# Scores of a cross attention as fp32 products in four 32-row groups instead of stacked bf16 parts

## What was changed

Queries and keys stay fp32 in SBUF as they leave the projection, 8 heads (128 channels) a tile. The 128 rows are four groups of 32, each with the channels of two heads. The keys are kept twice, once with the odd heads zeroed and once with the even ones (a copy scaled by a 0/1 column), so one product with 32 rows of queries as weights and 256 columns gives the scores of both heads. Group j writes PSUM bank j. A unit is 16 heads and fills four banks, the only score buffer; there are 5 units a group of batches, each engine's list is rewritten by units, and the jobs run about one group ahead. Splits, scratch, and their stores and loads are gone.

```diff
-OH = 8
-NO = NB * H // OH
+RG = 32
+NRG = P // RG
+UH = 16
+UNITS = [(0, 0), (1, 0), (2, None), (0, 1), (1, 1)]
+NU = len(UNITS)
...
-        s_ps = [banks(f"s_ps{i}", 2) for i in range(2)]
+        s_ps = banks("s_ps", NRG)
+        s_rows = s_ps[:, :].rearrange("p (j s a t) -> p j s a t", j=NRG, s=2, a=2)
+        s_heads = s_ps[:, :].rearrange("p (h t) -> p h t", h=UH)
...
-            def store_parts(g, n):
...
-            def load_pair(g, ahead, h):
...
-            def make_rest(g, n):
...
-            def make_third(g, n):
...
-            def round_second(g, m):
...
             # ACT, evacuate(g, job)
-                    m = SPLITS.index(job)
-                    r, w = split_shape(m)
-                        act.activation(whole[0:r, m % 2, 0:w], ps[0:r, 0:w], ACT.Copy)
-                    act.activation(parts[0:r, m % PR, 0, 0:w], ps[0:r, 0:w], ACT.Copy).then_inc(part1_made, 1)
+                elif kind == "q":
+                    after(act, s_filled, (g - 1) * NU + (4, 5, 3)[i])
+                    act.activation(q_T[i][:, :], ps[:, 0:(NB * S, NB * S, NB // 2 * S)[i]], ACT.Copy).then_inc(job_emptied, 1)
+                elif i < 2:
+                    after(act, s_filled, (g - 1) * NU + (4, 5)[i])
+                    act.activation(k_T[i][:, 0, :, :], tokens, ACT.Copy, scale=parity[:, 0:1])
+                    act.activation(k_T[i][:, 1, :, :], tokens, ACT.Copy, scale=parity[:, 1:2]).then_inc(job_emptied, 1)
+                elif i == 2:
+                    after(act, s_filled, (g - 1) * NU + 3)
+                    for a in range(2):
+                        for half in range(2):
+                            at = half * CT
+                            act.activation(k_T[2][at:at + CT, a, :, :], tokens[0:CT, 2 * half:2 * half + 2, :], ACT.Copy,
+                                           scale=parity[0:CT, a:a + 1])
...
             # DVE
+            def slot(g, n):
+                nxt, u = unit_of(g, n + 1)
+                if live(nxt, G):
+                    reduce_max(nxt, u)
+                    shift(nxt, u)
+                if live(g, G):
+                    sum_up(g, n)
+                    invert(g, n)
+                if n > 0 and live(g - 1, G):
+                    add_residual(g - 1, n - 1)
...
             # TensorE
-                after(pe, shifted, n - 1)
-                for i, (s, h) in enumerate(heads_of(o)):
-                    last = pe.matmul(s_ps[o % 2][:, i * T:(i + 1) * T], q_st[s // 2][:, h, s % 2, :],
-                                     k_st[s // 2][:, h, s % 2, :], start=True, stop=True)
+                after(pe, shifted, g * NU + u)
+                for s in range(2):
+                    b = s if pair is None else 2 * pair + s
+                    for j in range(NRG):
+                        rows = slice(j * RG, (j + 1) * RG)
+                        last = pe.matmul(s_rows[:, j, s, :, :], q_T[m][rows, b * S:(b + 1) * S], k_T[m][rows, :, b, :],
+                                         start=True, stop=True)
                 last.then_inc(s_filled, 1)
```

More of the change, by code:

```diff
@@ L66 @@
[L66 to L77, removed]
+LAST = [job for job in SEQ if job not in FIRST]
+RING = [("tr", 0, 0), ("tr", 0, 1), ("tr", 0, 2), ("y", 0, 0), ("tr", 0, 3),
[4 rows of a table added]
+LAST_SLOTS = 5
 def live(i, n):
     return not isinstance(i, int) or 0 <= i < n
-def shift_of(job):
-    return 1 if job in COPIES else 2
@@ L88, in jobs_of @@
[L88 to L117, removed]
@@ L120, in split_count, with job_count @@
[L120 to L141, removed]
+def job_count(g, job):
+    body = g - 1 if job in FIRST else g
+    if isinstance(body, int) and body == -1:
+        return FIRST.index(job) + 1
+    order = LAST if isinstance(body, int) and body == G - 1 else SEQ
+    return body * len(SEQ) + len(FIRST) + order.index(job) + 1
@@ L144, in xattn_kernel, with bank_of, unit_of, place_of @@
+def bank_of(g, job):
+    if isinstance(g, int) and (g == 0 and job in FIRST or g == G - 1 and job in LAST):
+        return (FIRST if job in FIRST else LAST).index(job) % 2
+    return SEQ.index(job) % 2
+def unit_of(g, n):
+    return (g + n // NU, n % NU) if n >= 0 else (g - 1, n + NU)
+def place_of(s, h):
+    m, j, ab = h // 8, h % 8 // 2, h % 2
+    if m < 2:
+        return PT_OF[m + 3 * (s // 2)], 4 * j + 2 * (s % 2) + ab
+    return PT_OF[2], 4 * (j + 2 * (s // 2)) + 2 * (s % 2) + ab
 def xattn_kernel(nc: bass.Bass, x, xT, cT, cT_small, wq, wk, wv, wko, wvo, wkt, wvt, wki, wvi, wo, bo, out):
@@ L182, in xattn_kernel @@
         small = sb("small", [P, MKV, NB, NSM])
+        c_few = sb("c_few", [P, CK, NB * B])
         ident = sb("ident", [P, P])
[L184 to L190, removed]
@@ L244, in xattn_kernel @@
         job_filled = sem("job_filled")
[L245 to L254, removed]
+        job_emptied = sem("job_emptied")
         v_spread = sem("v_spread")
@@ L281, in after, with groups, body @@
                 eng.wait_ge(s, value)
-        def groups(eng, slot):
-            def body(g):
-                for n in range(NO):
+        def groups(eng, slot, begun=0):
+            def body(g, at=0):
+                for n in range(at, NU):
                     slot(g, n)
-            body(0)
+            body(0, begun)
             with eng.Fori(1, G - 3) as g:
@@ L398, in _ @@
+            sp.dma_start(few_b, cT_small[1][:, 2:4, :]).then_inc(c_few_loaded, 16)
             load_c(0)
-            for which in range(2):
-                for s in LARGE:
-                    load_w(w0_raw if s == 0 else w3, s, which, w_kv_loaded)
+            for s in LARGE:
+                load_w(w0_raw if s == 0 else w3, s, 0, w_kv_loaded[0])
+            for i in range(len(SMALL)):
+                load_w(w_small[:, i, :, :], SMALL[i], 1, w_few_loaded[1])
+            for s in LARGE:
+                load_w(w0_raw if s == 0 else w3, s, 1, w_kv_loaded[1])
@@ L458, in _ @@
                 body(g)
-            finish(G, -2)
-            finish(G, -1)
+            for s in range(NB):
+                finish(G - 1, s)
             for i in range(2):
@@ new lines, in slot @@
+            def slot(g, n):
+                if live(g, G):
+                    scale(g, n)
+                if n == 0:
+                    if live(g - 1, G):
+                        oT_low(g - 1, 1)
+                    if live(g + 1, G) and not (isinstance(g, int) and g == 0):
+                        x_low(g + 1, 1)
+                        x_low(g + 1, 2)
+                if n == 1:
+                    if isinstance(g, int) and g == 0:
+                        pool.wait_ge(job_filled, job_count(0, ("kv", MKV - 1)))
+                        pool.wait_ge(w0_lo_made, MKV)
+                        pool.memset(v_flat, 0.0).then_inc(v_pad_cleared, 1)
+                    if live(g + 1, G):
+                        c_low(g + 1, 0)
+                        c_low(g + 1, 1)
+                if n == 2 and live(g - 1, G):
+                    oT_low(g - 1, 2)
+                    oT_low(g - 1, 3)
+                if n == 4:
+                    if live(g, G):
+                        oT_low(g, 0)
+                    if live(g + 2, G):
+                        x_low(g + 2, 0)
@@ new lines, in _ @@
+            act.wait_ge(pads_made, N_PADS)
+            act.wait_ge(parity_made, 2)
+            for i in range(3):
+                evacuate(0, ("q", i))
+            for k in range(CX):
+                x_high(1, k)
+            evacuate(0, ("kv", 0))
+            exponent(0, 0)
+            for i in range(2):
+                act.wait_ge(w_kv_loaded[i], 16 * 2)
+            for m in range(MKV):
+                act.activation(w0[0][:, :, m * P:(m + 1) * P], w0_raw[:, :, m * P:(m + 1) * P], ACT.Copy)\
+                   .then_inc(w0_hi_made, 1)
@@ new lines, in _ @@
+            evacuate(0, ("kv", 1))
+            evacuate(0, ("kv", 2))
+            act.wait_ge(w_o_loaded, 16 * 3)
+            act.activation(w_o[0][:, :, :], wo_raw[:, :, :], ACT.Copy).then_inc(wo_hi_made, 1)
+            def slot(g, n):
+                nxt, u = unit_of(g, n + 1)
+                if live(nxt, G):
+                    exponent(nxt, u)
+                if n == 0:
+                    if live(g + 1, G) and not (isinstance(g, int) and g == 0):
+                        x_high(g + 1, 1)
+                        x_high(g + 1, 2)
+                    if live(g, G):
+                        evacuate(g, ("kv", 3))
+                    copy_pT(g, n, 0)
+                    copy_pT(g, n, 1)
+                    if live(g, G):
+                        evacuate(g, ("kv", 4))
+                    copy_pT(g, n, 2)
+                    copy_pT(g, n, 3)
+                if n == 1:
+                    if live(g - 1, G):
+                        copy_oT(g - 1, n, 2)
+                        copy_oT(g - 1, n, 3)
+                    if live(g + 1, G):
+                        evacuate(g + 1, ("q", 0))
+                    copy_pT(g, n, 0)
+                    copy_pT(g, n, 1)
```

(246 more changed lines are left out.)

658 lines of the change are left out of this document (175 added, 483 removed), and 7 rows, old and new, of tables (PIECES, RING).

## What the kernel has to compute

```python
# x: 128 x 128 x 320, context: 128 x 128 x 512; 20 heads of 16 channels
q = heads(x @ to_q_w)
for seg in [0:77], [77:81], [81:85], [85:128]:      # each with its own key and value weights
    k, v = heads(ctx[:, seg] @ to_k_seg), heads(ctx[:, seg] @ to_v_seg)
    out += softmax(q @ k.T / 4) @ v                 # a softmax for each segment
result = merge(out) @ to_out_w + to_out_b + x       # all fp32
```

## Baseline

| | before |
|---|---|
| device time, median of 3 | 1624.01 us (1623.42 to 1624.97) |
| span of the profiled execution | 1623.1 us |
| TensorE products busy | 1573.5 us (97%) |
| TensorE weight loads busy | 1415.9 us (87%) |
| POOL busy | 1445.1 us (89%) |
| DVE busy | 1400.7 us (86%) |
| ACT busy | 1266.0 us (78%) |
| DMA moved | 366.26 MB, the hardware queue 86.2% of 16 engines |

### One profiled run, no edit

How to read it: one execution, slowest core, us unless ns; L and a number is a source line. 1 busy time by engine, 2 the same in 40 slices (tenths; PEclk the granted TensorE clock), 3 DMA queues, 4 the chain that set the end, 5 groups by cost and what they waited for, 6 DMA issues and landing times.

```text
span 1623.1 us, 51513 instructions
## 1 busy us (share of the span) xinstructions
PE 1573.5 (97%) x16248; PEld 1415.9 (87%) x16248; DVE 1400.7 (86%) x3359; ACT 1266.0 (78%) x2413; POOL 1445.1 (89%) x1643
## 2 busy tenths in 40 slices
PE   7979999999999999999999999999999999999976
PEld 3669999999999999999999999999999999999965
DVE  3358998988899898889899888989888898988896
ACT  1238888888888888888888888888888888888764
POOL 3559999999999999999999999999999999999865
PEclk9979999999999999999999999999999999999999
DMA  9678889889988988998998899899889889988871
GB/s 319 178 211 215 217 243 256 213 238 240 220 230 243 250 213 241 238 220 231 245 246 217 239 234 220 234 248 242 221 240 229 216 242 250 241 218 240 210 144 34
DMA packets 423237, 366.26 MB, mean 226 GB/s; under 512 B 19041, under 2 KB 394274, under 8 KB 418850
## 3 DMA queue, kind: packets, MB, share of 16 engines
q1 hardware_dynamic: 423202, 365.80, 86.2%
HBM read 216.38 MB, written 149.34 MB: 225 GB/s over the span
## 4 chain that ended last, share of the span: by engine, by line
POOL 63%; issue 21%; PE 7%; DVE 3%; DMA 2%; SPq 1%; POOLq 1%; ACT 1%; ACTq 0%
POOL probs L526 31%; POOL whole L494 9%; POOL x_lo L515 7%; POOL parts L500 5%; POOL probs L529 5%; POOL oT L560 4%; POOL c L507 2%; PE ring_ps L890 2%; DVE l_seg L802 1%; PE job_ps L939 1%; DMA probs<-in_L_xattn_to_v_others_w 1%; PE job_ps L926 1%; DVE probs L775 1%; PE ring_ps L1026 1%; DVE m_seg L759 1%
## 5 line engine op out<-in xcount | busy, mean ns | idle before, releaser
L526 POOL TENSOR_TENSOR probs<-probs,rl 128x616 f32<-128x616 f32 (+1 forms) x640 | 630.6, 1008 | 44.6 <-DVE rl L813 44.1
L802 DVE TENSOR_REDUCE l_seg<-probs 128x8 f32<-128x616 f32 (+1 forms) x640 | 386.2, 645 | 86.7 <-ACT probs L641 83.1
L653 ACT ACTIVATE pT<-ring_ps 128x512 f32<-128x512 f32 x640 | 382.5, 605 | 73.1 <-PE ring_ps L1026 69.3
L1026 PE MATMUL ring_ps<-ident,probs 128*128 128x128 f32 x2560 | 390.7, 278 | 17.8 <-DVE y_all L824 9.1
L775 DVE TENSOR_TENSOR probs<-s_ps,m_seg 128x616 f32<-128x616 f32 (+1 forms) x640 | 387.5, 648 | 0.0
L759 DVE TENSOR_REDUCE m_seg<-s_ps 128x8 f32<-128x616 f32 (+1 forms) x640 | 371.4, 623 | 3.8 <-PE s_ps L999 0.2
L641 ACT ACTIVATE probs<-probs 128x1024 f32<-128x1024 f32 x320 | 342.6, 1071 | 5.2 <-DVE probs L779 5.2
L1026 PEld LDWEIGHTS ring_ps<-ident,probs 128*128 128x128 f32 x2560 | 290.7, 143 | 51.5 <-issue 24.9
L939 PE MATMUL job_ps<-c,w 128*128 128x312 f32 x1860 | 305.4, 314 | 2.7 <-POOL c L507 2.7
L939 PEld LDWEIGHTS job_ps<-c,w 128*128 128x128 f32 x1860 | 273.0, 190 | 3.0 <-POOL c L507 3.0
L500 POOL TENSOR_TENSOR parts<-whole,parts 128x512 bf16<-128x512 f32 x180 | 195.3, 1085 | 26.0 <-ACT parts L627 25.9
(11 more groups left out here) (71 smaller groups left out, 2058.7 us busy)
## 6 DMA issues: line engine op xcount, KB each, us to landing
q_all<-q_scratch SPq DMA_DIRECT2D x64, 960.0 KB, 7.5
k_all<-k_scratch SPq DMA_DIRECT2D x64, 960.0 KB, 11.8
c_in<-in_cT SPq DMA_DIRECT2D x32, 1024.0 KB, 5.2
x_raw<-in_xT SPq DMA_DIRECT2D x32, 768.0 KB, 7.2
q_scratch<-parts SPq DMA_DIRECT2D x64, 384.0 KB, 5.3
k_scratch<-parts SPq DMA_DIRECT2D x64, 384.0 KB, 5.1
x_res<-in_x SPq DMA_DIRECT2D x128, 160.0 KB, 5.0
out<-y_all SPq DMA_DIRECT2D x128, 160.0 KB, 3.9
```

The lines of the kernel that those rows point to most:

```text
L526: pool.tensor_tensor(pr[:, :, a:e], pr[:, :, a:e], r[:, :, s:s + 1].broadcast_to((P, OH, e - a)), ALU.mult)
L653: act.activation(pT[:, h:h + QH, :], ring_ps[i][:, :].rearrange("p (h s) -> p h s", h=QH), ACT.Copy)\
L802: dve.tensor_reduce(l_seg[:, o % 2, :, s:s + 1], pr[:, :, a:e], axis=AX.X, op=ALU.add)
L1026: last = pe.transpose(ring_ps[i][:, k * S:(k + 1) * S], probs[:, (o % NR) * OH + q * QH + k, :], ident[:, :])
```

## A guess before measuring

TensorE was taken as the bound, its weight loads deciding: 43.5 us of loads plus 2.5 of gaps make 46.0 us a group, 32 times that 1472, plus ends of 73, is 1545 us; range 1485 to 1635 in 8 of 10.

## Timing with the edit

Run time went up by 1.6%.

The changed kernel takes 1649.78 us (1649.08 to 1650.34, four executions) against 1624.43 us on the same chip: 1.0157 times the time before, 95% interval 1.0142 to 1.0171. It is 25 us slower.

The account below looks back on a forecast made before the run.

Parts of the forecast that it names:

- The step that said TensorE had 4 us of gaps a group that would shrink to 2.5: TensorE, steady groups: gaps at handoffs go from 4 to 2.5 us, as POOL no longer presses and DVE's summing covers refills.
- The load work: TensorE's weight loads in a steady group were to fall from 44.0 to 43.5 us.
- The step that priced the products: TensorE, scores: eight 256-column products a unit, 0.25 us for a pair side by side, about 0.5 us if row groups overlap.
- the sum: TensorE, scores: weight loads decide, 0.114 us each, 0.91 us a unit, 4.6 us a group against 5.15 before.
- not overlapping: Rival, TensorE scores: row groups run apart, 2.0 us a unit, group 50.5 us, kernel about 1690 us; slower had chance 0.18.
- The step on POOL: POOL, steady groups: nearly as full as TensorE, falls to near 32 us a group; its relief alone gives little beyond handoff gaps.
- The step on the ends: Start and end outside the steady groups: 88 us shrink to about 73, with no scratch written and read before first scores.

## Looking back

### Why the prediction was wrong

The forecast was 1545 us (1485 to 1635) and faster with a chance of 0.79; the kernel went from 1624.4 to 1649.8 us. A group of four batches was to take 46.0 us and took 49.00; over 32 groups that is 96 of the 105 us by which the forecast missed.

**The main cause.** TensorE set the time before and after, and the change gave it no less work. Measured by doubling all score products, 16 more heads cost 0.86 us in the fp32 form and 0.89 us in the bf16 form. In columns streamed: the old scores are one bf16 pass of 128 columns a head, and the trace has one after the other at 0.056 us, so a pass of 256 columns is some 0.11 us. In the new form each product is two instructions, the four row groups run together (their instructions start 6 to 7 ns apart), and one such quartet of instructions follows the other after 0.216 us, so four products cost 0.43 us, four times 0.11. That is four passes of 256 columns for two heads, shared by four row groups: 4 x 256 / 2 / 4 = 128 columns a head again. The zeros that mask the other head double the columns, the fp32 format makes the passes fourfold, and together they use up the four row groups to the last column. Taking the fp32 format alone away (bf16 tiles, same row groups, masks and schedule) took the kernel from 1650 to 1562 us. The Trainium skill, "FP8 and Floating Point Precision", TensorE Precision Notes, lists true fp32 as "4 passes through PE array"; the trace agrees: a quartet of fp32 products costs 0.43 us of streaming (0.86 for two), which is four times the 0.107 us that 256 columns take at one a clock of the granted 2.4 GHz, an estimate that the 0.056 us for 128 columns bears out.

A rival is that the weight loads set these 0.216 us, since four fp32 loads, overlapped, take 0.205 of them. The third query product speaks against it: its fp32 instructions of 256 columns, in pairs, follow each other after the same 0.216 us, and their loads take 0.14 us of it and leave 0.07 free.

**What came on top, a group of four batches.** The group grew from 47.46 to 49.00 us. The runs of row-group products have a price of their own that doesn't grow with their length: 0.09 us ahead of the run, 0.10 between its first two quartets and 0.11 behind its last, 0.31 us a unit of 16 heads and 1.5 us a group. The octets (8 heads) of the old kernel stood at 0.49 us where eight more products cost 0.45, 0.4 us a group. Together with the 0.15 us a group less of streaming, the scores cost TensorE 1.0 us a group more (5.38 and 0.47 ahead of them, against 4.87). The Trainium skill, "TensorEngine Tiling (Array Packing)", Key Properties, says that changing the tiling mode drains TensorE; these pauses agree with that, and no run here tells a drain from another cost of starting and ending such a run. Most of the rest is waits for ACT's copies that free a PSUM bank, 1.08 us a group where it was 0.61, above all where ACT makes four masked key copies (1.91 us) and a value copy (0.59) before it copies the values' product out. Three of the four masked copies and most of one query copy left out took the kernel from 1650 to 1641 us, so these waits are real, but only some of them come back when one cause is taken off: half of the wait returned one bank later. Where each of the rest comes from was not settled.

**The step that said TensorE had 4 us of gaps a group that would shrink to 2.5.** Wrong, and the costliest: it read the time without a weight load (480 - 440 us in ten groups) as idle. It isn't. The load work did fall as forecast, to 43.2 us a group (423.39 us in 480, at 49.0 a group; forecast 43.5), and the group got longer. A run of scores loads weights for 0.74 us and streams for 1.08; a load ends before its product does. With all score products doubled in the kernel before, the group grew by 3.9 of the 4.5 us added, so the true reserve was about half a microsecond, not four; the trace has 0.61 us a group of waits for other engines there.

**The step that priced the products.** It took the twelve records of the third query product in 1.52 us as six pairs of 256 columns at 0.25 us. Six products in the code give twelve records, since a plain fp32 product is two instructions; a pair of products side by side costs 0.43 us and so does a quartet at full overlap. The products therefore were 0.86 us a unit and not 0.5, they and not the weight loads decide, and the unit measured 1.08 us, with the pause ahead of it 1.17, where the sum had 0.91. For the same reason "not overlapping" was underpriced: by these numbers an estimated 3.4 us a unit, not 2.0. (That rival also compares its 10 us a group with 6, where the sum had 4.6.)

**The step on POOL.** That relief of POOL would give little more than the gaps was right: POOL made 9 us a group shorter in the kernel before brought 10.7 us of 1624, 0.36 us a group. The forecasts of the load that remains were close (POOL 30.5 us a group against 32 forecast, DVE 39.9 against 39, ACT 36.7 against 35), and worth nothing because none of the three set the pace. Nor did the end of the DRAM round trip make up for it: the DMA engines went from 0.90 to 0.19 busy.

**The step on the ends.** What the steady groups leave of the span, its start and its end, was put at 88 us, from ten groups in 480 us, and forecast to shrink by 15. The group was 47.46 us and not 48.0, and with 32 equal groups taken off the ends went from 104 to 80 us, by 24: scores begin 50.5 us sooner, 15 us of that are lost again in the first group, and the work after the last score is 10.2 us longer; a unit is twice as large, which may be why, and no run tested it. The reason given, that no scratch is written and read before the first scores, was the smaller part: most of the 50.5 us is work of the start that the new list does later. This softened the loss and did not turn it.

**The rival that was named, row groups that don't overlap, did not happen.** Sixteen instructions of 374 ns and more each pass in 1.08 us.

### What to carry to other kernels

- Where TensorE is busy all the time, count the columns that stream, passes and zero padding included, before anything else: rows of the array won by tiling can be spent in full on passes and masks, and relief of four other resources buys nothing.
- Time between weight loads is no reserve when products are longer than their loads. Doubling one kind of product shows the real reserve, and it also splits a run's cost into what grows with the work and what doesn't.
- A run of products on part of the array has a price at its start and end, here 0.31 us. An estimate that counts only the products inside the run misses it, and a part of it shows in the trace as time of the work ahead.
- A long copy put ahead of the one that frees a PSUM bank is felt on TensorE, and with two banks the wait that is cured in one place partly returns at the next.

### What the runs showed of the hardware

- A plain fp32 product gives two instructions with two weight loads in the trace, and one of 32 rows by 256 columns lasts 374 ns, against 272 ns for its bf16 form; transposes of fp32 are one instruction each.
- Row-group products of the four groups start 6 to 7 ns apart and overlap in full: a quartet of fp32 instructions of 256 columns takes 0.216 us, the same as a pair of the third query product.
- A run of fp32 row-group products between work on the whole array cost 0.31 us that did not grow with the number of products: 0.09 us ahead of it, 0.10 between its first two quartets, 0.11 behind it. A bf16 unit that nothing held up stood at 0.33 us; by the 0.107 us for 256 columns an estimated 0.21 of that is streaming and 0.11 stands behind it, with the same 0.09 us ahead.
